# Cross attention with a standard deviation: where v lives between the two parts, and when its first copy is made

## What was changed

The buffer that the projections fill with v moves to the object whose tensors live through both parts. The wait for the stores of v leaves the end of `project` and stands in `attend`'s queue program ahead of its first loads of v. ScalarE starts `attend` with a one-element exponential in place of the copy and square of the first head's v; these come after the first eight exponentials of the first head. The first head's maxima start one projection tile later.

```diff
@@ class Maxima
+        self.v_rows = sb("v_sb", [P, self.KT * P * GH], F32)
...
+        self.v_stored = sem("v_stored")
@@ project
-    MAX0, ROWS0, MAX1, ROWS1 = 2, 11, 12, 21
+    MAX0, ROWS0, MAX1, ROWS1 = 3, 11, 12, 21
...
-        v_sb = sb("v_sb", [P, HEADS, TT, HD], F32)
+        v_sb = mx.v_rows[:, :].rearrange("p (h t d) -> p h t d", t=TT, d=HD)
...
-        v_stored = sem("v_stored")
+        v_stored = mx.v_stored
...
             for s in stored:
                 sp.wait_ge(s, B * 4 * 32)
-            sp.wait_ge(v_stored, B * CT * 32)
             sp.wait_ge(mask_stored, B * CT * 32)
@@ attend, SyncE
+            sp.wait_ge(mx.v_stored, B * (C // P) * 32)
             for j in range(3):
                 load_v(0, j)
@@ attend, ScalarE
-            square_v(0, 0)
+            act.activation(table[:, :], ones[:, 0:1], ACT.Exp).then_inc(table_back, 1)
 
             def body(g):
                 for j in range(GH):
                     for p in range(PHASES):
                         for kt in TILES[p]:
                             exp(g, j, kt)
+                        if p == 0 and j == 0 and not exists(g - 1):
+                            square_v(g, 0)
```

More of the change, by code:

```diff
@@ L239, in project @@
         mask_row = mx.k_sb[mx.MASK_ROW:mx.MASK_ROW + 1, mx.GH - 1, :]
-        v_flat = v_sb[:, :, :, :].rearrange("p h t d -> p (h t d)")
+        v_flat = mx.v_rows
         w_raw = [out_hi[:, :, :].bitcast(F32).rearrange("p s (c o) -> p (s c) o", o=C)]
```

## What the kernel has to compute

```python
q = einsum('oc,bct->bot', Wq, x) + bq        # B=8, C=512, T=1024
k = einsum('oc,bct->bot', Wk, kv) + bk
v = einsum('oc,bct->bot', Wv, kv) + bv       # 16 heads of 32 channels
attn = softmax(where(kv_mask, (q * d**-0.5) @ k, -inf))
mean = attn @ v
std = sqrt(relu(attn @ (v * v) - mean * mean))
out = (instance_norm(x, mask) * std + mean) * mask
```

## Where the time went without the edit

| | before |
|---|---|
| median of 3 runs (lowest to highest) | 2595.15 us (2594.33 to 2595.71) |
| profiled execution: its own time, its span | 2595.92 us, 2594.1 us |
| PE busy | 2528.4 us (97%) |
| DVE, POOL, ACT busy | 2118.8 us (82%), 1865.0 us (72%), 1630.6 us (63%) |
| chain that ended last, PE's share | 75% |
| L149 DVE row maximum, mean of one | 682 ns |
| L992 DVE sum of three tiles, mean of one | 1893 ns |
| L910 ACT exponential, mean of one | 623 ns |
| L139, L836 PE maximum and score matmuls, mean of one | 410 ns, 400 ns |

### Profiler output for the unedited kernel

How to read it: one execution, slowest core, us unless ns; L and a number is a source line. 1 busy time by engine, 2 the same in 40 slices (tenths; PEclk the granted TensorE clock), 3 DMA queues, 4 the chain that set the end, 5 groups by cost and what they waited for, 6 DMA issues and landing times.

```text
span 2594.1 us, 46851 instructions
## 1 busy us (share of the span) xinstructions
PE 2528.4 (97%) x11008; PEld 1469.4 (57%) x11008; DVE 2118.8 (82%) x3336; ACT 1630.6 (63%) x2983; POOL 1865.0 (72%) x791
## 2 busy tenths in 40 slices
PE   7999999989999999999999999999999999999994
PEld 5888888765555555555555555555555555555541
DVE  6555555559999999999999999999999899999984
ACT  4333333226677777777677777777777777777774
POOL 1000000017899999999999999999999999999992
PEclk9999999989999999999999999999999999999997
DMA  7666666633333334333334433334334333333332
GB/s 251 230 229 228 225 229 227 216 108 83 97 100 100 99 99 110 102 99 107 99 103 108 108 107 99 99 107 106 103 103 103 101 102 108 101 99 99 99 85 74
DMA packets 220423, 327.75 MB, mean 126 GB/s; under 512 B 90401, under 2 KB 140577, under 8 KB 220385
## 3 DMA queue, kind: packets, MB, share of 16 engines
q1 hardware_dynamic: 220384, 327.29, 42.9%
HBM read 190.58 MB, written 101.97 MB: 113 GB/s over the span
## 4 chain that ended last, share of the span: by engine, by line
PE 75%; issue 1%; DMA 1%; ACT 0%; DVE 0%; POOL 0%; POOLq 0%; SPq 0%; ACTq 0%; DVEq 0%
PE pv L848 35%; PE qk_max L139 20%; PE score L836 18%; PE qk_max L862 2%; DMA recip<-recip_rows 0%; DMA recip_rows<-recip_m 0%; ACT probs L910 0%; POOLq L656 0%; DMA v_sb_<-v_rows 0%; SPq L787 0%; POOL mean_ L1108 0%; POOL sq L1109 0%; ACT sq L940 0%; DMA recip_mask<-mask_rows 0%; DMA sum_rows<-sum_sb 0%
## 5 line engine op out<-in xcount | busy, mean ns | idle before, releaser
L149 DVE TENSOR_REDUCE maxima<-qk_max 128x1 f32<-128x512 f32 x2048 | 1249.9, 682 | 157.4 <-PE qk_max L139 147.3
L910 ACT ACTIVATE probs<-score 128x512 f32<-128x512 f32 x2048 | 1030.5, 623 | 239.1 <-PE score L836 232.3
L848 PE MATMUL pv<-probs,vv_sb 128*64 128x512 f32 x4096 | 936.7, 599 | 0.0
L1091 POOL TENSOR_TENSOR last<-last,probs 128x1024 f32<-128x1024 f32 x378 | 901.1, 2384 | 32.4
L139 PE MATMUL qk_max<-k_sb,q_sb 97*128 97x512 f32 x2048 | 837.8, 410 | 9.2 <-PEq L210 6.8
L836 PE MATMUL score<-q_sb,k_sb 99*128 99x512 f32 x2048 | 817.1, 400 | 3.3 <-ACT probs L910 3.3
L1087 POOL TENSOR_TENSOR last<-probs 128x1024 f32<-128x1024 f32 x126 | 299.7, 2378 | 619.3 <-ACT probs L910 619.3
L848 PEld LDWEIGHTS pv<-probs,vv_sb 128*64 128x64 f32 x4096 | 271.6, 137 | 527.5 <-issue 481.3
L139 PEld LDWEIGHTS qk_max<-k_sb,q_sb 97*128 97x128 f32 x2048 | 389.5, 190 | 290.4 <-issue 213.7
L992 DVE TENSOR_REDUCE first<-probs 128x512 f32<-128x1536 f32 x256 | 484.6, 1893 | 15.6 <-ACT probs L910 15.4
L836 PEld LDWEIGHTS score<-q_sb,k_sb 99*128 99x128 f32 x2048 | 389.9, 191 | 114.4 <-ACT probs L910 39.2
(11 more groups left out here) (73 smaller groups left out, 1698.7 us busy)
## 6 DMA issues: line engine op xcount, KB each, us to landing
q_sb<-q_hi SPq DMA_DIRECT2D x256, 128.0 KB
k_sb<-k_hi SPq DMA_DIRECT2D x256, 128.0 KB
raw<-x SPq DMA_DIRECT2D x32, 512.0 KB, 7.0
raw<-kv SPq DMA_DIRECT2D x32, 512.0 KB, 3.3
q_hi<-out_hi SPq DMA_DIRECT2D x32, 512.0 KB, 2.7
q_lo<-out_lo SPq DMA_DIRECT2D x32, 512.0 KB, 4.0
k_hi<-out_hi SPq DMA_DIRECT2D x32, 512.0 KB, 2.7
k_lo<-out_lo SPq DMA_DIRECT2D x32, 512.0 KB, 3.6
```

The lines of the kernel that those rows point to most:

```text
L149: dve.tensor_reduce(self.maxima[:, at:at + 1], self.qk_max[:, (n // 2 + 1) % 2, n % 2, :], AX_X, ALU.max).then_inc(self.max_taken, 1)
L848: mm = pe.matmul(pv[64 * half:64 * half + 64, :], vv_sb[:, j, kt, :], probs[:, j % 2, kt, cols], start=(kt == 0), stop=(kt == KT - 1))
L910: act.activation(probs[:, j % 2, kt, cols], score[:, bank_of(i), :], ACT.Exp, scale=SCALE).then_inc(probs_ready, 1)
L1091: pool.tensor_tensor(last5[:, :], last5[:, :], probs[:, j % 2, kt, :], ALU.add).then_inc(last_added, 1)
```

## Expected

TensorE was taken to pace the loop behind the seam, so earlier value products reach the end. Minus 2.4 us in the projections and minus 4.7 at the seam made minus 7.1, to 2588.1 us, range 2586.0 to 2591.0.

## On the chip

Change in run time: -0.32%.

| | before | after |
|---|---|---|
| median of 8 runs (lowest to highest) | 2595.36 us (2594.27 to 2596.29) | 2587.20 us (2585.55 to 2588.52) |
| ratio, 95% interval | | 0.9968 [0.9959, 0.9978] |
| profiled execution: its own time, its span | 2595.92 us, 2594.1 us | 2585.55 us, 2583.8 us |

The change makes the kernel 8.2 us faster by the medians. The profiled execution of after is the fastest of its eight, so the two spans differ by 10.4 us (unrounded).

What follows compares the result with a forecast made beforehand.

Steps and rivals of the forecast that it cites:

- The wait in the last projections: Last batch of projections, first row-maximum matmul: a projection tile runs while the mask row lands, minus 2.4 us.
- The restart at the seam: Seam between the parts: TensorE restarts at about 561.1, 3.2 us earlier, without waiting for v to land.
- The way from the restart to the first value product: Behind the seam: eight score-and-maximum pairs at half clock to 568.5, first value product near 574.0 in place of 578.7.
- The limit at the end: Before the first value product: VectorE's three-tile sum (1.9 us) and five maxima, or ScalarE's two copies and six exponentials.
- The slower ending by the clock: Behind the seam: copies' pauses hold half clock another 15 us, giving about 2603 us; slower had chance 0.05.
- The table for the exponential: At the seam: the first exponential, at 568.60 before, can start near 562.5, once the table is in.

## Review

### Why the prediction was right in its sum, and where its terms missed

The prediction was 2588.1 us, 7.1 us less than before; the kernel came to 2587.2. The main cause of the gain is that TensorE stands still less at two places, as predicted: a wait of 2.4 us in the last projections is gone, and the way over the seam between the parts, from the last projection matmul to the first product of exponentials with v (the first value product), is 5.0 us shorter (21.65 to 16.63). TensorE paces everything behind (60.00 of 60.00 us busy), so the shifts reach the end. With the first maxima one tile later alone, the kernel fell by 4.3 us in the mean of 11 runs; with the two edits at the seam alone, by 3.8; together these make 8.1, and the whole change gave 8.0 in the mean, 8.2 by its medians.

- **The wait in the last projections.** The prediction took 2.4 us, the length of the wait for the keys' mask row. This term was mis-sized: the maxima moved alone gave 4.3 us. The step that failed was to price the wait by its length. Idle for 2.3 to 2.4 us, TensorE was granted half clock for 3.4 us right behind the wait in three of five traces that hold it, and where that happened the next pair of maxima came 4.87 us later in place of 3.3, so it cost about 1.6 us more. Between two places that all traces share, the wait cost 2.6 us with the clock full and 4.2 with half clock behind it. With the wait filled with matmuls that nothing reads, its length kept, the kernel was 0.8 us faster in the mean, with no such stretch in its trace. With the 2.6 that makes 3.4 of the 4.3. Where the last 0.9 us comes from is not shown; the two means are uncertain by 0.4 and 0.3 us, so it may be chance.
- **The restart at the seam.** The prediction put it 3.2 us earlier, by the end of issue of the last v store. It came 2.6 us earlier: TensorE's idle time went from 6.82 to 4.21 us. From the end of that issue (557.26) to the restart (558.10) 0.84 us passed, where the prediction had left 0.3. What the barrier no longer holds is the landing of the stores: before, 3.45 us passed from the end of the issue to the restart. After, the first v load behind the stores is issued 3.1 us after their issue has ended (560.36), and for most of that time the DMA engines still moved data, at 286 to 291 GB/s until 559.3; from 559.8 on they moved none.
- **The way from the restart to the first value product.** The prediction had 12.9 us, against 14.4 before; it took 12.0. It counted on half clock for eight pairs of a score and a maximum matmul; half clock it was (0.50), but it rose after some 5.5 us, during the seventh pair. The limit at the end was the one named: the chain of waits goes through VectorE's maxima and its sum of three tiles (1.83 us) into the last scores.
- **Why both edits at the seam are needed.** v lands when its stores and loads are done, whatever the barrier does: its loads are issued 6.9 to 7.0 us behind the last projection matmul with the wait for the stores moved or not. With the wait for the stores moved alone, TensorE came back 2.6 us sooner and then stood still for 3.98 us behind its third score, as the exponentials waited behind the copy of v: the first value product came only 0.25 us nearer. With the copy moved alone it came 2.6 us nearer. With both it came 5.0 us nearer in the trace of the whole change.
- **The slower ending by the clock.** The prediction feared that the pauses made by the copies hold half clock for another 15 us. The half-clock stretch became shorter instead, some 5.5 us behind the restart in place of 11.5. That goes with the wait of TensorE behind its third score, 1.7 us before: in the three kernels with the copy moved it is gone, and half clock behind the restart lasted 3.4 to 5.5 us; in the four where TensorE stands idle at the seam and then waits 1.6 to 4.0 us there, it lasted 9.1 to 12.0. Half clock was not the cause of the seam's length either: with TensorE kept busy up to 0.70 us ahead of its restart and the clock full, the first value product still came 21.5 us after the projections, for the exponentials waited and half clock came back with that wait.
- **The table for the exponential.** The prediction let the first exponential start once its table is in. The load took 1.28 us and ended 0.1 us before the first score was ready, so it cost next to nothing; before, it stood between the copy and the first exponential. The Trainium skill gives about 1283 ns for it (ScalarE: Activation LUTs, "What ACT_TABLE_LOAD costs"); the trace agrees. A drain of about 1380 ns that the same section adds doesn't show here: before, 1.31 us lay between the end of the copy and the first exponential (567.29 to 568.60).

The sum came nearer than its terms: the projections gave about 1.9 us more than predicted and the seam, by its own run, 0.9 less (3.8 in place of 4.7). That these misses offset each other was luck; the mechanism at both places was right.

### What to carry to other kernels

A wait moved to a later place pays only if the engine that it frees doesn't run into the same data a few instructions on: look for what the other engines do first behind the barrier, and move that too. Put work that needs the late data behind work that doesn't. A short wait of TensorE in a dense stretch can cost more than its length, since half clock can follow it; work of its own order in that place, as the projection tile here, saves both.

### What the runs showed of the hardware that was not expected

- An idle time of 2.3 to 2.4 us between dense matmuls was followed by 3.4 us at half clock in three of five executions, not in all. In one of them TensorE started 10 matmuls in these 3.4 us, where 17 fitted at full clock.
- The same holds for where half clock begins at the seam: with the same 4.2 us of idle time, the whole change restarted at 0.50, and the two edits at the seam alone at 1.00, with 0.50 from 0.6 us later on and once more on the first value products.
- In the last group, where TensorE pauses for 0.3 to 0.7 us between phases, all five traces with the idle wait in the projections had one or two stretches of 3.4 us at half clock, and the three without it had none. One trace each can't tell whether that is chance; it is left open, and may hold part of the 0.9 us that is missing above.
- The executions of one kernel spread over 2.0 to 4.6 us, about what one to three such stretches cost, so changes of a few us are to be read from means of many runs and from the trace together.
